# A graph layer on one core: one first product per dense group instead of two, with the row work shared out anew

**Profiler page.** How to read it: one execution, slowest core, us unless ns; L and a number is a source line. 1 busy time by engine, 2 the same in 40 slices (tenths; PEclk the granted TensorE clock), 3 DMA queues, 4 the chain that set the end, 5 groups by cost and what they waited for, 6 DMA issues and landing times.

```text
span 1097.6 us, 24831 instructions
## 1 busy us (share of the span) xinstructions
PE 950.9 (87%) x6322; PEld 782.5 (71%) x6322; DVE 835.8 (76%) x3370; ACT 613.2 (56%) x2194; POOL 767.9 (70%) x798
## 2 busy tenths in 40 slices
PE   5789999999999999999987768565988988889883
PEld 4578888888878887888876657554777766767672
DVE  6998999999989889999986566552666757676764
ACT  2278888888888888888896455451112111111211
POOL 5688888888888888888736546565456656566643
PEclk9899999999999999999998878755989989899987
DMA  6255666655655666566542222111011111111110
GB/s 189 83 158 181 198 186 191 189 187 186 187 186 191 187 182 196 181 187 196 183 142 78 68 60 80 50 36 36 18 30 35 35 37 36 36 36 39 40 33 22
DMA packets 80164, 125.38 MB, mean 114 GB/s; under 512 B 15661, under 2 KB 31239, under 8 KB 79990
## 3 DMA queue, kind: packets, MB, share of 16 engines
q1 hardware_dynamic: 62838, 94.59, 26.1%
q0 software_dynamic: 15744, 29.71, 10.9%
q10 hardware_dynamic: 1536, 0.56, 0.3%
HBM read 56.85 MB, written 70.48 MB: 116 GB/s over the span
## 4 chain that ended last, share of the span: by engine, by line
PE 59%; issue 11%; DVE 10%; another core or an unknown queue 7%; POOL 6%; ACT 5%; DMA 1%; ACTq 1%; DVEq 0%; SPq 0%; POOLq 0%
PE ps L462 17%; PE ps L558 12%; PE ps L514 7%; PE ps L498 5%; PE ps L459 5%; PE ps L573 4%; PE ps L508 3%; ACT work L654 2%; DVE work L1014 2%; PE ps L487 2%; PE ps L483 2%; POOL work L381 2%; PE ps L583 1%; POOL work L393 1%
## 5 line engine op out<-in xcount | busy, mean ns | idle before, releaser
L462 PE MATMUL ps<-w_cen,xT 128*128 128x128 f32 x1768 | 279.6, 296 | 0.0
L462 PEld LDWEIGHTS ps<-w_cen,xT 128*128 128x128 f32 x1768 | 230.0, 198 | 52.0 <-issue 52.0
L558 PE MATMUL ps<-work,w_cen 128*128 128x256 f32 x784 | 207.1, 423 | 1.2 <-issue 1.2
L558 PEld LDWEIGHTS ps<-work,w_cen 128*128 128x128 f32 x784 | 162.1, 212 | 34.2 <-issue 5.2
L357 POOL DMA_INDIRECT out_rows<-outb,scat_i x98 | 98.7, 1007 | 109.1 <-ACT outb L695 84.1
L654 ACT ACTIVATE work<-work,st 128x128 f32<-128x128 f32 x394 | 163.9, 485 | 2.7 <-issue 1.6
L685 ACT COPY xT<-ps 128x256 f32<-128x256 f32 x49 | 18.2, 372 | 253.6 <-remote 125.4
L357 POOL DMA_INDIRECT x_table<-work,scat_i x98 | 99.9, 1020 | 76.8 <-ACT work L654 51.4
L514 PE MATMUL ps<-w_cen,work 128*128 128x128 f32 x984 | 140.6, 287 | 12.0 <-issue 4.5
L1014 DVE TENSOR_TENSOR work<-ps,xT 128x1024 f32<-128x1024 f32 x98 | 118.8, 1213 | 42.0 <-remote 28.5
L902 DVE BATCH_NORM_STATS2 bn<-ps 128x6 f32<-128x128 f32 x369 | 85.0, 285 | 75.3 <-remote 33.7
(11 more groups left out here) (139 smaller groups left out, 1736.1 us busy)
## 6 DMA issues: line engine op xcount, KB each, us to landing
rows<-in_x SPq DMA_DIRECT2D x97, 256.0 KB
x_table<-work SPq DMA_DIRECT2D x97, 256.0 KB
out_rows<-outb SPq DMA_DIRECT2D x97, 256.0 KB
x_dst_table<-x_dst SPq DMA_DIRECT2D x98, 64.0 KB
rows<-x_dst_table SPq DMA_DIRECT2D x24, 256.0 KB
y_root<-in_type_line SPq DMA_DIRECT2D x12, 192.0 KB
rows<-in_x,src_i POOLq DMA_INDIRECT x98
x_dst<-in_x,dst_i POOLq DMA_INDIRECT x98, 3.5
```

Of the source, the lines that this page charges most:

```text
L462: last = pe.matmul(bank[:, cols(m, m + 1)], xT[:, 1 - b, m, :], w_cen[:, w, :], start=False, stop=not edge, skip_group_check=True)
L558: last = pe.matmul(MT[b][:, 0:PAIR * D], w_cen[:, W_BASE + m, :], prod[:, b, m, :, :].rearrange("p t d -> p (t d)"), start=(m == 0), stop= ...
```

**Timings so far.**

- time, median of 3: 1098.54 us (1089.38 to 1101.03)
- the profiled execution: 1099.43 us, span 1097.6 us, mean granted clock 0.924
- PE busy: 950.9 us (87%)
- DVE busy: 835.8 us (76%)
- POOL busy: 767.9 us (70%)
- ACT busy: 613.2 us (56%)

**Reference program.**

```python
def layer0(x, src, dst, edge_weight):
    e = x[src] * (1.0 + softplus(coeff_raw) * edge_weight[:, None])
    pooled = relu(layer_norm(e @ pool_w + pool_b, ln_pool_g, ln_pool_b))
    aggregate = maximum(segment_max(pooled, dst), 0.0)
    h = concatenate([x, aggregate], axis=-1) @ final_w + final_b
    return relu(layer_norm(h, ln_final_g, ln_final_b))

x1 = layernorm(x + layer0(x, src, dst, edge_weight))
# layer1: basis-decomposed messages, mean over a node's edges, plus x1 @ root + bias
out = layernorm(x1 + layer1(x1, src, dst, edge_type))
```

**Change tried.** The second first product and its weights are dropped. VectorE reads the single product H and multiplies it by row factor and gamma, tile by tile, one step later than before, and it makes all four tiles of x1. The variance of H now comes from ScalarE, which squares its four tiles and sums them. GpSimd makes no x1 any more; it multiplies each gathered tile by its edge factor ahead of the transpose, and the pool bias enters by a small product, so that the tensor hp goes. The gathers by source lose their bounds check. The edge groups share the new code.

```diff
-        w_cen = sb("w_cen", [P, 13, D])
+        w_cen = sb("w_cen", [P, 12, D])
         vec_raw = sb("vec_raw", [P, 7, D])
         vec_cen = sb("vec_cen", [P, 3, D])
-        bias3 = sb("bias3", [PARTS, 2, CH * D], BF16)
+        bias3 = sb("bias3", [PARTS, CH * D], BF16)
+        pool_bias3 = sb("pool_bias3", [PARTS, D], BF16)
...
-        hp = sb("hp", [P, D])
...
+            def scale_src(t):
+                slot = t % SLOTS
+                pool.wait_ge(src_in[slot], 16 * (t // SLOTS + 1))
+                r = rows[:, slot, SRC, :]
+                pool.tensor_tensor(r, r, e_scale[:, t:t + 1].broadcast_to([P, D]), ALU.mult).then_inc(S["scaled"], 1)
+
             for t in range(2):
                 gather_src(t)
                 gather_dst(t)
+            pool.wait_ge(S["e_ready"], 1)
...
-                if pool_shares(s, 4):
-                    pool.wait_ge(S["dve_m"], s - 3)
-                    need(pool, S["pe_c"], s - 5)
-                    if is_dense(s, 6):
-                        pool.wait_ge(x1_stored[b], 16 * since(0, s, 4 + b, 2))
-                    pool.tensor_scalar(x1[:, b, CH - 1, :], hn[:, (s - 4) % SLOTS, CH - 1, :],
-                                       st[:, 7, ROOT - 1:ROOT], st[:, 3, CH - 1:CH], ALU.mult, ALU.add) \
-                        .then_inc(S["pool_x"], 1)
-                if s == 1:
-                    pool.wait_ge(S["vectors_in"], 16 * 3)
-                if is_tile(s, 1):
-                    pool.wait_ge(S["dve_te"], s)
-                    q = pooled[:, b, :]
-                    pool.tensor_tensor(q, q, vec_raw[:, BET_P, :], ALU.add).then_inc(S["pool_p"], 1)
-                if is_dense(s, 1):
-                    pool.wait_ge(S["dve_t"], s)
-                    h = hn[:, (s - 1) % SLOTS, :, :]
-                    pool.tensor_tensor(h, h, vec_raw[:, BET_F:BET_F + 1, :].broadcast_to([P, CH, D]),
-                                       ALU.add).then_inc(S["pool_b"], 1)
...
+                if is_tile(s, -1):
+                    scale_src(s + 1)
+                if s == 2:
+                    pool.wait_ge(S["vectors_in"], 16 * 4)
+                if is_dense(s, 2):
+                    pool.wait_ge(S["dve_t"], s - 1)
+                    h = hn[:, (s - 2) % SLOTS, :, :]
+                    pool.tensor_tensor(h, h, vec_raw[:, BET_F:BET_F + 1, :].broadcast_to([P, CH, D]),
+                                       ALU.add).then_inc(S["pool_b"], 1)
+                if is_tile(s, 2):
+                    pool.wait_ge(S["dve_te"], s - 1)
+                    q = pooled[:, b, :]
+                    pool.tensor_tensor(q, q, vec_raw[:, BET_P, :], ALU.add).then_inc(S["pool_p"], 1)
...
-                    dense_products(HD, 0, W_TOP, 0).then_inc(S["pe_b"], 1)
...
-                    dense_products(HG, 1, W_GAM, 0).then_inc(S["pe_bg"], 1)
...
+                if is_group(c, 1):
+                    pe.wait_ge(S["act_a"], s)
+                if is_group(c, 1):
+                    need(pe, S["dve_t"], s - 2)
+                    pe.matmul(H[1 - b], ones3[:, :], bias3[:, :], start=True, stop=False, skip_group_check=True)
+                    for m in range(CH):
+                        last = pe.matmul(H[1 - b][:, cols(m, m + 1)], xT[:, 1 - b, m, :], w_cen[:, W_TOP, :],
+                                         start=False, stop=is_dense(c, 1), skip_group_check=True)
+                        if not is_dense(c, 1):
+                            last = pe.matmul(H[1 - b][:, cols(m, m + 1)], agg_now[:, 1 - b, m, :],
+                                             w_cen[:, W_BOT, :], start=False, stop=True, skip_group_check=True)
+                    last.then_inc(S["pe_b"], 1)
...
+                if is_tile(c, 2):
+                    pe.wait_ge(S["dve_te"], s - 1)
+                if is_tile(c, 3):
+                    pe.wait_ge(S["pool_p"], s - 2)
+                    need(pe, S["dve_scan"], s - 3)
+                    pe.transpose(PT, pooled[:, 1 - b, :], ident[:, :]).then_inc(S["pe_cp"], 1)
+                if is_tile(c, 1):
+                    pe.matmul(HE, ones3[:, :], pool_bias3[:, :], start=True, stop=False, skip_group_check=True)
+                    pe.matmul(HE, xT[:, 1 - b, SRC, :], w_cen[:, W_POOL, :],
+                              start=False, stop=True, skip_group_check=True).then_inc(S["pe_e"], 1)
+                if is_group(c, 0):
+                    need(pe, S["act_a"], s)
+                    pe.wait_ge(rows_in[slot], 16 * since(i, c + SLOTS, slot, SLOTS))
+                    if is_tile(c, 0):
+                        pe.wait_ge(*((S["first_scaled"], 1) if c == 0 else (S["scaled"], s)))
+                    for m in range(CH + 1 if is_tile(c, 0) else CH):
+                        last = pe.transpose(XT[:, cols(m, m + 1)], rows[:, slot, m, :], ident[:, :])
+                    last.then_inc(S["pe_a"], 1)
...
-                    for m in range(CH - pool_shares(c, 4)):
-                        last = nc.scalar.activation(x1[:, b, m, :], hn[:, (c - 4) % SLOTS, m, :], ACT.Identity,
-                                                    bias=st[:, 3, m:m + 1], scale=st[:, 7, RES + m:RES + m + 1])
-                    last.then_inc(S["act_x"], 1)
...
+                def squared(bank, kind):
+                    for m in range(CH):
+                        last = nc.scalar.activation(junk[:, kind, m, :], bank[:, cols(m, m + 1)], ACT.Square,
+                                                    accum_out=squares[:, b, kind * CH + m:kind * CH + m + 1])
+                    return last
+
+                if is_group(c, 1):
+                    act.wait_ge(S["pe_b"], s)
+                    squared(H[1 - b], 0).then_inc(S["act_h"], 1)
+                if is_dense(c, 6):
+                    act.wait_ge(S["pe_d"], s - 5)
+                    squared(Y[b], 1).then_inc(S["act_y"], 1)
...
-                if is_group(c, 1):
-                    dve.wait_ge(S["pe_b"], s)
-                    bank = HD if is_dense(c, 1) else H[1 - b]
-                    for m in range(CH):
-                        last = own.mark(dve.bn_stats(bn[:, m, :], bank[:, cols(m, m + 1)])) if m < CH - 1 \
-                            else dve.bn_stats(bn[:, m, :], bank[:, cols(m, m + 1)]).then_inc(S["dve_h"], 1)
-                if is_tile(c, 1):
-                    dve.wait_ge(S["pe_e"], s)
-                    hp_at = own.mark(dve.scalar_tensor_tensor(hp[:, :], HE, e_scale[:, bass.ds(s - 1, 1)],
-                                                              vec_cen[:, 2, :], ALU.mult, ALU.add))
...
-                        last = dve.tensor_tensor(
-                            hn[:, (c - 1) % SLOTS, :, :], HG.rearrange("p (c d) -> p c d", c=CH),
-                            st[:, 7, 0:CH].unsqueeze(2).broadcast_to([P, CH, D]), ALU.mult)
...
+                if 2 <= c <= GROUPS + 3:
+
+                    own.need(own.count)
+                    if is_group(c, 2):
+                        dve.wait_ge(S["act_h"], s - 1)
+                    if is_dense(c, 7):
+                        dve.wait_ge(S["act_y"], s - 6)
                     if is_group(c, 4):
                         need(dve, S["dve_m"], s - 4)
+                    own.mark(dve.tensor_scalar(st[:, 5, TOP:ROOT + CH], squares[:, 1 - b, :], 1.0 / D, LN_EPS,
+                                               ALU.mult, ALU.add))
+                    at = moments(EDG, TOP)
+                    own.mark(dve.tensor_tensor(st[:, 3, RES:TOP], bn[:, RES:TOP, 1], bn[:, RES:TOP, 4], ALU.add))
+                    read_at = own.count
                     own.need(at)
+                    at = spread(EDG, TOP)
                     own.need(at)
+                    own.need(variance(EDG, TOP))
+                    dve.reciprocal(st[:, 6, :], st[:, 5, :]).then_inc(S["dve_q"], 1)
+                if is_group(c, 3):
+                    if is_dense(c, 3):
+                        dve.wait_ge(S["pool_b"], s - 2)
+                    h = hn[:, (c - 3) % SLOTS, :, :].rearrange("p c d -> p (c d)")
+                    dve.scalar_tensor_tensor(h, h, 0.0, rows[:, (c - 3) % SLOTS, 0:CH, :].rearrange("p c d -> p (c d)"),
+                                             ALU.max, ALU.add).then_inc(S["dve_v"], 1)
+                    own.need(read_at)
+                    dve.wait_ge(S["dve_v"], s - 2)
+                    for m in range(CH):
+                        own.mark(dve.bn_stats(bn[:, RES + m, :], hn[:, (c - 3) % SLOTS, m, :]))
+                if 2 <= c <= GROUPS + 3:
+                    dve.wait_ge(S["act_q"], s - 1)
+                if is_tile(c, 2):
+                    need(dve, S["pe_cp"], s - 3)
+                    dve.scalar_tensor_tensor(pooled[:, b, :], HE, st[:, 7, EDG:EDG + 1],
+                                             vec_raw[:, GAM_P, :], ALU.mult, ALU.mult).then_inc(S["dve_te"], 1)
                 if is_group(c, 4):
+                    dve.scalar_tensor_tensor(st[:, 3, TOP:TOP + CH], st[:, 3, RES:TOP], -0.5, st[:, 7, RES:TOP],
```

(193 more changed lines are left out.)

99 lines of the change are left out of this document (21 added, 78 removed).

**Predicted.** The prediction took TensorE to bound the dense groups, then VectorE at about 4.9 to 5.4 us a step. At 5.25 us instead of 5.36, 98 steps save about 10 us, giving 1090 us, range 1060 to 1128 us.

**Effect.** Slower: a run takes 12.7% more time than it did.

The changed kernel takes 1234.35 us (median, 1227.86 to 1238.65) against 1094.95 us (1088.08 to 1101.03) for the kernel before: ratio 1.1269, 95% interval 1.1231 to 1.1307. It is slower by about 139 us.

The account below looks back on a forecast made before the run.

Parts of the forecast that it names:

- What limits the dense groups: Dense groups: TensorE, busy 99.4 of 100 us, sets the pace; with one product removed, VectorE takes over as the limit.
- TensorE's own share: Dense groups: removing one of two products and one bias product lowers TensorE to about 4.0 us a step.
- x1 on VectorE at 0.6 to 1.1 us a step: Dense groups: four tiles of x1 come to VectorE, estimated at 0.15 to 0.27 us each, 0.6 to 1.1 us together.
- The sum that gave 1090 us: Dense groups: VectorE needs 4.9 to 5.4 us; with a step of 5.25 us, 98 steps save about 10 us.
- The strongest way to a slower kernel: Dense groups: GpSimd's wide beta addition falls beside VectorE's x1, the step grows to 5.6 us; end near 1130 us.
- The rest of VectorE's sum: Dense groups, VectorE: from 4.9 us, 1.9 go and 1.1 come for scalings, besides x1; about 4.9 to 5.4 us needed.
- the one wide row of before: Profile before: one tensor_scalar row, 753 ns for 1024 columns, used with tile-sized rows to estimate x1 on VectorE.
- the 0.2 us allowed for lost overlap: Dense groups, VectorE: small variance operations lose the statistics that filled their waits, perhaps 0.2 us.
- ScalarE and GpSimd would not limit: GpSimd and ScalarE were each forecast to lose a little work, with VectorE as the limit.
- the edge groups come out even: Edge groups: forecast to come out about even, with no saving or loss counted.
- its slower case: Edge groups: VectorE's extra x1 work delays the scatters, alongside a 5.6 us dense step; end near 1130 us.

**Why the prediction was wrong.**

**What limits the dense groups.** It was forecast that TensorE sets the pace and that VectorE takes over once a product is gone. That was right: TensorE fell from 99 to 74 of 100 us, VectorE rose from 91 to 97 and waits for nobody. TensorE's own share was forecast to fall to 4.0 us a step and is 4.9 us (73.7% of 6.64), at a lower granted clock (a mean of 0.88 after 1.00); since it waits for VectorE, that cost nothing that a trace shows. But the step that VectorE sets is 6.64 us long and not 5.25: it was 5.38 us before, so 97 steps lost 122 us instead of saving 10.

**The step that failed: x1 on VectorE at 0.6 to 1.1 us a step.** The sum that gave 1090 us priced it as if VectorE ran it alone. In the changed kernel its four tiles took 2.14 us, because GpSimd's beta addition, 1.30 us, starts 0.16 us after the first of them in every dense step, and the second waits it out. This is the main cause of the loss. With the addition left out and all else kept, x1 fell from 615 to 358 ns a tile, the step from 6.64 to 5.73 us, and the whole kernel from 1234 to 1140 us, from a ratio of 1.127 to one of 1.052 against the kernel before: more than half of the loss. With the addition kept but moved behind x1, x1 took 341 ns a tile, and other operations were held in its place, so that the kernel still took 1209 us.

In the steady dense steps of the kernel before, the same wide addition (L393) held nothing of VectorE's: it ran beside the statistics of the product, the hp tile and the scan, which read PSUM. The 279 instructions of L902 that met it took 270 to 300 ns, the 90 that did not up to 301. The change moved it beside x1. That trace also had a sign of such waits. There GpSimd made its tile of x1 beside VectorE's residual sum L924 (x added after the ReLU), and took 0.69 to 1.00 us for it, while its addition on as many elements took 0.45. From 200 to 500 us it ended 0.24 to 0.32 us after the sum in every step:

```profile
L381 POOL TENSOR_SCALAR work<-work,st x56: 694/996/1003, 200.7 to 496.3; 128x128 f32<-128x128 f32 x56
...
302.26 0.68 DVE L924 SCALAR_TENSOR_TENSOR work<-work,rows 128x512 f32<-128x512 f32 x1
...
302.55 0.72 POOL L381 TENSOR_SCALAR work<-work,st 128x128 f32<-128x128 f32 x1
...
303.66 1.26 POOL L393 TENSOR_TENSOR work<-work,vec_raw 128x512 f32<-128x512 f32 x1
...
303.91 0.69 DVE L902 BATCH_NORM_STATS2 bn<-ps 128x6 f32<-128x128 f32 x3 [0.36 <-PE ps L462]
...
304.72 0.33 DVE L906 SCALAR_TENSOR_TENSOR hp<-ps,e_scale,vec_cen 128x128 f32<-128x128 f32 x1
```

The Trainium skill, page "SBUF — State Buffer", section "Who interferes with whom", states that VectorE in a two-port mode, or with two inputs in SBUF while GpSimd reads SBUF, shares a port pair with GpSimd, and that the second to start is blocked until the first has finished. The traces agree where they bear on it: one x1 instruction as long as the addition (1.30 us), a form with two SBUF tensors held as well (up to 1.38 us), scalings out of PSUM not held (339 to 350 ns beside GpSimd's smaller addition), and GpSimd held when VectorE was first (with the addition moved, 1.64 us instead of 1.27 in each of the 12 steps in which VectorE's one-hot had begun before it). Which mode x1 ran in, no trace shows.

**The strongest way to a slower kernel.** The prediction named this overlap, the wide beta addition beside x1, but sized it at a step of 5.6 us and an end near 1130 us, where 6.64 and 1234 us were measured; the range ended at 1128 us. The place was right; the size, 0.35 us more than the forecast step, was too small for one operation waiting for nearly the whole of the other.

**The rest of VectorE's sum.** Without the addition VectorE is busy 5.5 us a step (96% of 5.73), against the forecast 4.9 to 5.4. Two terms lie there. x1 alone costs 1.04 us a step, near the top of its range: its lower end leaned on the one wide row of before, 1024 columns in 753 ns, but tiles of 128 columns follow one another every 0.26 us, as the scalings do. And the chain of small variance operations takes 1.05 us, from 303.00 to 304.05 us in that kernel. In the kernel before, such operations kept VectorE about 0.6 us a step, between the statistics; with x1 made by the other instruction the whole chain took 0.84 us. So the 0.2 us allowed for lost overlap was about right, and another 0.2 us came on top. In the kernel without the addition two of these operations end, in all 53 steps of 200 to 500 us, within 0.03 us of the end of one of GpSimd's gathers; the one on eight columns takes a median of 0.36 us there and 0.14 us with x1 in the other form. This looks like the same kind of wait, but no run took the gathers away, and the residual sum ran beside gathers in its usual 628 ns.

**ScalarE, GpSimd and the edge groups.** That ScalarE and GpSimd would not limit was right: ScalarE is busy 70 and GpSimd 64 of 100 us, and both wait for VectorE. A step holds 4.2 us of GpSimd's work instead of 4.8, and 4.6 us of ScalarE's as before. That the edge groups come out even was wrong by about 13 us: from the first scatter to the first gather of the last stage it took 171 us before and 184 after, and 186 without the addition, which does not run there. The forecast had named later scatters in its slower case. The scatters now wait for x1 on VectorE, 80 us in all, where they waited 51 us for ScalarE; what of the 13 us this explains was not tried.

**What to carry to other kernels.**

When work moves to VectorE, price it by what runs beside it on GpSimd, not by its duration alone: with both in SBUF, the one that starts second can wait until the other has ended, as a tile of x1 did here (0.34 us alone, 1.30 beside the addition). If a semaphore releases a long GpSimd instruction at the very moment when VectorE goes on to SBUF-only work, the two meet in every step. Moving the long instruction moved most of the wait with it (6.64 to 6.46 us a step). What passed unharmed beside GpSimd's additions here were scalings, statistics and the scan out of PSUM, so a long GpSimd instruction belongs beside such work, as the kernel before had it. Statistics of one SBUF tensor passed as well: 239 of them ran beside GpSimd's product with the edge factors, in 275 to 296 ns. And a line whose mean differs between two stages at the same shape is a reason to look at its minimum and maximum before the mean is believed.

**What was not expected of the hardware.**

- With the addition moved behind x1, an operation on eight columns took 874 ns on average beside it, and 140 ns with x1 in the other form, where nothing held it: the wait did not go by the size of the one that waits.
- At 128 float32 columns, tensor_scalar from SBUF was no faster than scalar_tensor_tensor out of PSUM: four of either took 1.11 and 1.12 us, though 1024 int32 columns of tensor_scalar on 48 partitions took 0.74 us.
